# Part of an output projection moved from the tail into the attention, and another order of loads and stores in a row pass

## The edit

Of the eight row groups (j) of Wo, the first five of tiles 12 to 15 are now computed in the attention, in eight pairs of it, and added to x there (`wo_part`, `part_add`); the tail computes the other three. The bias of tile 15 is added earlier. In the row pass SyncE's turn is now: load x of tile it + 2, store tile it - 2, load W of turn it + 2; it was: store tile it - 3, load W, load x. A helper used by it, unchanged, is `by_columns`, which splits a matmul into two halves of 64 columns.

```diff
--- before.py
+++ after.py
@@ -291,6 +291,16 @@
 
     KIN = 12
     P0 = 141
+
+
+    PH = 5
+    PART = {P0 + 96: 30, P0 + 97: 31, P0 + 99: 24, P0 + 100: 25, P0 + 104: 26, P0 + 106: 27,
+            P0 + 112: 28, P0 + 113: 29}
+
+
+    def bo_count(k):
+        return 7 if k == TC - 1 else k + 1 + (k > 5)
+
     def d_tp(k):
         return pTb[:, 1024:2048] if k < KIN else pEb[:, 0:1024]
 
@@ -323,7 +333,7 @@
     bv = Sems(nc, "bv", "mm ev")
     pr = Sems(nc, "prep", "pj sq ce sp ss sg cl gr rt tr te wr rk rq nm vs")
     at = Sems(nc, "att", "al sg av g0 g1 ev")
-    wo = Sems(nc, "wo", "mm bo ev")
+    wo = Sems(nc, "wo", "mm bo ev pm pe")
     ffD = Sems(nc, "ffD", FFSEM + " he ld0 ld1 ld2 ld3 ld4 st0 st1 st2 st3 st4")
     ao_ld = (ao.ld0, ao.ld1, ao.ld2, ao.ld3, ao.ld4)
     ffB_st = (ffB.st0, ffB.st1, ffB.st2, ffB.st3, ffB.st4)
@@ -569,8 +579,10 @@
                 bo_add(k + 2)
             elif 3 <= k < KIN - 1:
                 bo_add(k + 1)
+                if k == 4:
+                    bo_add(TC - 1)
             elif k == KIN - 1:
-                for m in range(KIN, TC):
+                for m in range(KIN, TC - 1):
                     bo_add(m)
 
 
@@ -621,15 +633,17 @@
             load_x(k)
         for i in range(2):
             load_w(i)
-        for it in range(TC + 3):
-            if it >= 3:
-                k = it - 3
+
+
+        for it in range(TC + 2):
+            if XS <= it + 2 < TC:
+                load_x(it + 2)
+            if it >= 2:
+                k = it - 2
                 y.wait_ge(ffB.oe, k + 1)
                 y.dma_start(out=xrows(dxb1, k), in_=xrow(k)).then_inc(ffB_st[k % XS], 16)
             if it + 2 < TC:
                 load_w(it + 2)
-            if XS <= it + 2 < TC:
-                load_x(it + 2)
 
 
         def load_x1(k):
@@ -1150,7 +1164,7 @@
             return (by_columns if tc < KIN else t.matmul)(
                 ps, colT[:, T * j + 128 * tc:T * j + 128 * (tc + 1)],
                 Wb1[:, 1024 * j + 512 * nn:1024 * j + 512 * (nn + 1)],
-                start=(j == 0), stop=(j == HP - 1))
+                start=(j == (0 if tc < KIN else PH)), stop=(j == HP - 1))
 
 
 
@@ -1181,13 +1195,15 @@
                 if w < KIN:
                     t.wait_ge(wo.ev, 2 * w + 1)
                 else:
-                    t.wait_ge(ffD.oe, 2 * (w - 2))
+                    t.wait_ge(wo.pe, 2)
                 norm_tp(ffD.app, w - 1, xab, ffD.tp, d_tp(w - 1))
             if r == 5:
                 if w < KIN:
                     t.wait_ge(wo.ev, 2 * w + 2)
+                if w == KIN:
+                    t.wait_ge(wo.pe, 4)
                 if w == KIN + 1:
-                    t.wait_ge(ffD.oe, 2 * (w - 2))
+                    t.wait_ge(wo.pe, 6)
                 if 1 <= w <= KIN:
                     t.wait_ge(ffD.xe, w)
                     for dc in range(DC):
@@ -1203,6 +1219,25 @@
                 t.wait_ge(ffD.oe, 2 * (w - 2) + 1)
                 ffn_o_mm(w - 2, pF, 1, by_columns).then_inc(ffD.om, 1)
 
+
+        def wo_part(p):
+            w, nn = PART[p] // 2, PART[p] % 2
+            t.wait_ge(wo.pe, sum(q < p for q in PART))
+            if p == P0 + 96:
+                t.wait_ge(at.ev, 24 + PH)
+                t.wait_ge(ffD.oe, 2 * KIN - 4)
+            if p == P0 + 99:
+                t.wait_ge(ffD.xe, KIN)
+            if p == P0 + 104:
+                t.wait_ge(ffD.oe, 2 * KIN - 2)
+            if p == P0 + 112:
+                t.wait_ge(ffD.oe, 2 * KIN)
+            for j in range(PH):
+                mm = by_columns(pF, colT[:, T * j + 128 * w:T * j + 128 * (w + 1)],
+                                Wb1[:, 1024 * j + 512 * nn:1024 * j + 512 * (nn + 1)],
+                                start=(j == 0), stop=(j == PH - 1))
+            mm.then_inc(wo.pm, 1)
+
         t.wait_ge(ffB.oe, TC)
         t.wait_ge(pr.sq, PRE)
         scores(0)
@@ -1217,6 +1252,8 @@
                 kq_pair(p)
             elif p < P0 + 8 * (KIN + 2):
                 ff_pair((p - P0) // 8, (p - P0) % 8)
+            if p in PART:
+                wo_part(p)
         key_sums(32 * TC - 2)
         key_sums(32 * TC - 1)
 
@@ -1226,7 +1263,7 @@
                 if w >= KIN + 2:
                     t.wait_ge(wo.ev, f - 3)
                 ps = psab(w)[:, 512 * (f % 2):512 * (f % 2) + 512]
-                for j in range(HP):
+                for j in range(PH, HP):
                     mm = wo_mm(f, j, ps)
                 mm.then_inc(wo.mm, 1)
 
@@ -1249,6 +1286,7 @@
 
         t.wait_ge(at.sg, 32 * TC)
         t.wait_ge(at.ev, 32)
+        t.wait_ge(wo.pe, len(PART))
         wo_tile(12)
         wo_tile(13)
         tail_tp(12)
@@ -1461,9 +1499,16 @@
             ps = pF if w < KIN else psab(w)[:, 512 * nn:512 * (nn + 1)]
             v.wait_ge(wo.mm, f + 1)
             if nn == 0:
-                v.wait_ge(wo.bo, w + 1)
+                v.wait_ge(wo.bo, bo_count(w))
             xv = xdrow(w)[:, 512 * nn:512 * (nn + 1)]
             v.tensor_tensor(xv, ps, xv, ALU.add).then_inc(wo.ev, 1)
+
+        def part_add(p):
+            w, nn = PART[p] // 2, PART[p] % 2
+            v.wait_ge(wo.pm, sum(q <= p for q in PART))
+            v.wait_ge(wo.bo, bo_count(w))
+            xv = xdrow(w)[:, 512 * nn:512 * (nn + 1)]
+            v.tensor_tensor(xv, pF, xv, ALU.add).then_inc(wo.pe, 1)
 
         def d_apply(k):
             v.wait_ge(ffD.rt, k + 1)
@@ -1537,6 +1582,8 @@
             kq_pair(p)
             if P0 <= p < P0 + 8 * (KIN + 2):
                 ff_pair((p - P0) // 8, (p - P0) % 8)
+            if p in PART:
+                part_add(p)
         gated_sums(31)
```

## The computation

```python
x = x + attn_a(layernorm(x))          # circular binding; becomes one matrix per batch row
x = x + ffn(layernorm(x))             # 8 experts of rank 16, top 2
x = x + attn_b(x)                     # 16 heads of 64
x = x + ffn(layernorm(x))

# attn_b
q = l2norm(split_heads(x_norm @ Wq)); k = l2norm(split_heads(x_norm @ Wk))
v = split_heads(x @ Wv)
align = einsum('bhtd,bhsd->bhts', q, k)
resonance = sigmoid((align - THRESH) * SHARP)
modulation = resonance * gate_q[..., :, None] * gate_k[..., None, :]
collapse = einsum('bhts,bhsd->bhtd', modulation, v)
return collapse.transpose(0, 2, 1, 3).reshape(B, T, D) @ Wo + bo
# ffn
topw, sel = top_k(xs @ Wg, 2); cw = scatter of softmax(topw)
out = einsum('ter,erd->td', einsum('td,edr->ter', xs, A) * cw[..., None], B)
```

## Where the time went without the edit

| | before |
|---|---|
| median of 3 runs | 977.91 us (975.43 to 1002.46) |
| profiled execution, its own time | 977.64 us |
| span of the slowest core (others from 962.9 us) | 976.1 us |
| TensorE busy | 847.5 us (87%) |
| ScalarE busy | 661.1 us (68%) |
| VectorE busy | 397.3 us (41%) |
| GpSimd busy | 384.7 us (39%) |
| granted TensorE clock, cores | 0.962 to 0.973 |

### Its profile

The page is one execution under the profiler, slowest core; times in us unless marked ns, Lnnn a source line. Parts: engine busy times, 40 slices in busy tenths (PEclk is TensorE's granted clock), DMA queues, the critical chain, the costliest instruction groups (busy, mean ns, idle before and its releaser), DMA issues.

```text
span 976.1 us, 20015 instructions; the slowest of 8 cores (962.9 to 976.1 us)
## 1 busy us (share of the span) xinstructions
PE 847.5 (87%) x6382; PEld 363.0 (37%) x6382; DVE 397.3 (41%) x759; ACT 661.1 (68%) x736; POOL 384.7 (39%) x434
## 2 busy tenths in 40 slices
PE   4579995969989987879999999999989999999774
PEld 2345462424444443433333333333323333333232
DVE  5753110055556554033433243333334545545235
ACT  4641011224544544668999999999999999999932
POOL 3332200045555654385465646644432112212200
PEclk9999997988999999989999999999999999999987
DMA  6597506302544551044123215542241222132102
GB/s 218 156 166 90 22 33 184 75 23 65 132 148 142 163 172 45 2 109 100 46 57 89 74 48 98 124 115 67 73 132 34 82 93 98 66 107 84 72 22 87
DMA packets 40904, 90.59 MB, mean 93 GB/s; under 512 B 14563, under 2 KB 15331, under 8 KB 39782
## 3 DMA queue, kind: packets, MB, share of 16 engines
q1 hardware_dynamic: 24662, 77.75, 26.7%
q0 software_dynamic: 16144, 11.57, 8.8%
HBM read 82.63 MB, written 17.70 MB: 103 GB/s over the span
## 4 chain that ended last, share of the span: by engine, by line
PE 66%; issue 8%; DMA 7%; ACT 6%; DVE 6%; POOL 3%; DVEq 3%; SPq 1%; ACTq 0%; POOLq 0%
PE pP L724 14%; PE pP L1140 12%; PE pA L1124 4%; PE pP L1124 4%; PE pB L1124 4%; PE pA L929 4%; ACT xt L1681 3%; DMA xt<-x 3%; PE pP L864 3%; DVEq L1278 2%; PE pB L945 2%; PE pP L717 2%; PE pA L913 1%; PE pB L913 1%; PE pB L803 1%
## 5 line engine op out<-in xcount | busy, mean ns | idle before, releaser
L1681 ACT ACTIVATE xt<-pA 128x1024 bf16<-128x1024 f32 x171 | 180.8, 1057 | 9.3 <-PE pA L1124 8.5
L1681 ACT ACTIVATE xt<-pB 128x1024 bf16<-128x1024 f32 x171 | 180.6, 1056 | 6.8 <-PE pB L1124 6.2
L1681 ACT ACTIVATE xt<-pP 128x1024 bf16<-128x1024 f32 x170 | 179.5, 1056 | 6.4 <-PE pP L1124 5.7
L1140 PE MATMUL pP<-xt,act 128*64 128x512 bf16 x1024 | 161.3, 394 | 1.2 <-ACT xt L1681 1.2
L724 PE MATMUL pP<-fmA,Wb 128*64 128x512 bf16 x768 | 100.2, 381 | 7.6 <-issue 7.5
L502 POOL TENSOR_TENSOR rr<-rr,mhalf 128x16 f32<-128x16 f32 (+1 forms) x24 | 93.7, 3903 | 24.0 <-DVE graw L1409 15.2
L536 POOL TENSOR_TENSOR handle<-act 128x512 bf16<-128x512 bf16 x48 | 54.3, 1132 | 109.6 <-DVE act L1431 109.6
L1431 DVE TENSOR_SCALAR act<-pP,qkb 128x512 bf16<-128x512 f32 x48 | 36.0, 751 | 105.1 <-PE pP L724 105.1
L1124 PE MATMUL pB<-act,act 64*128 64x512 bf16 x342 | 66.5, 384 | 8.6 <-ACT xt L1681 5.6
L1140 PEld LDWEIGHTS pP<-xt,act 128*64 128x64 bf16 x1024 | 36.7, 108 | 96.8 <-issue 96.8
L1124 PE MATMUL pA<-act,act 64*128 64x512 bf16 x342 | 66.7, 385 | 6.8 <-ACT xt L1681 5.0
(11 more groups left out here) (201 smaller groups left out, 1274.6 us busy)
## 6 DMA issues: line engine op xcount, KB each, us to landing
xt<-x SPq DMA_DIRECT2D x32, 512.0 KB, 5.8
xb<-xt SPq DMA_DIRECT2D x16, 512.0 KB, 6.9
xt<-rn SPq DMA_DIRECT2D x16, 512.0 KB, 6.0
xt<-rn SPq DMA_DIRECT2D x32, 256.0 KB, 3.9
scf<-rn SPq DMA_DIRECT2D x64, 128.0 KB, 3.1
xt<-xb SPq DMA_DIRECT2D x12, 512.0 KB, 3.7
y<-xt SPq DMA_DIRECT2D x12, 512.0 KB, 2.7
act<-bWk SPq DMA_DIRECT2D x8, 512.0 KB, 4.8
```

The costliest lines, as they stand in the source:

```text
L1140: mm = t.matmul(pS[64 * a:64 * a + 64, :], act1[:, 1024 * sc + 128 * hp + 64 * a: 1024 * sc + 128 * hp + 64 * (a + 1)], RB[:, 1024 * (i % ...
L1681: s.activation(RB[:, 1024 * (i % 4):1024 * (i % 4) + 1024], score_ps(i)[:], AF.Sigmoid, bias=-THRESH * SHARP, scale=SHARP).then_inc(at.sg, 1)
```

## Timing with the edit

The edit saved 0.71% of the run time.

| | before | after |
|---|---|---|
| median | 977.91 us | 971.29 us |
| ratio, 95% interval | | 0.9929 [0.9902, 0.9955] |
| span of the slowest core, profiled execution | 976.1 us | 968.4 us |
| mean span of the eight cores, profiled execution | 970.2 us | 964.1 us |

A forecast was written before the change was run, and what follows sets the result against it. TensorE and ScalarE were taken to set the row pass, TensorE the filler pairs, and remaining chained work the tail. 5 + 6.5 - 2.5 = 9 us off 977.9 gave 969 us, 8 times in 10 between 962 and 976.

The forecast's parts named there:

- 5 us from the row pass: Row pass: of 16.6 us of VectorE's waits for x, about 11 turns times 0.46 us, 5 us, come back.
- 6.5 us from the tail: Tail: 40 of 64 Wo matmuls leave, 8.6 to 13.3 us of TensorE, but other work stays, so 6.5 us gained.
- 2.5 us lost at the end of the attention: End of the attention: eight pairs with fillers, each 0.36 us over ScalarE, less buffering, plus bank conflicts, cost about 2.5 us.
- x came late because its load stood behind the load of W: Row pass: W's load waits for a GpSimd copy; with x first, x comes nearly a turn earlier.
- most of the wait wouldn't come back: Row pass: TensorE and ScalarE then set the pace at 10.82 us a turn, so most of 16.6 us isn't given back.
- 0.36: End of the attention: TensorE needs 2.2 us in a pair with a filler, 0.36 us over ScalarE's 1.81 us.
- VectorE's adds and statistics stay: Tail: VectorE's eight adds and four statistics remain, as do tile 12's chain and four feed-forward turns, holding the gain to 6.5 us.
- The predicted way to no gain: Row pass paced by GpSimd and TensorE anyway, fillers stalling and late bias costing 8 us, tail giving 5; ends at 981 us.

## Looking back

### Why the prediction was right in direction and size, and where its terms were off

The main cause of the 7 us (977.91 to 971.29 us, ratio 0.9929) is two independent gains. In the row pass the load of x no longer stands behind a load of W that waits for GpSimd: with this new order of SyncE alone the kernel took 0.9963 of the time before. And 40 of the 64 Wo matmuls of the tail now run in the attention, where they cost less than the tail gains: with this alone it took 0.9957. The product is 0.992. The prediction said 969 us, as 5 us from the row pass, 6.5 us from the tail and 2.5 us lost at the end of the attention.

**Row pass: the mechanism was right, the size read from one core.** The prediction said that x came late because its load stood behind the load of W, which waits for a GpSimd copy. With only the two loads swapped, VectorE's waits for x (15.3 to 20.8 us on each core before) went to zero and the stretch from the first to the last add took 162.1 us in the mean of eight cores, as with the whole new order (162.0 to 162.4 us); with only the store moved they stayed at 15.4 to 21.5 us and the stretch took 166.5 us. So it is the place of x behind W, not the store. SyncE issued its loads and stores in program order here, and a wait ahead held what stood behind it: in the row pass before it waited 14 times for GpSimd's fold, 171.4 us in all, 47.7 us of it once at the start. The Trainium skill (DMA: Bandwidth & Descriptors, Issuing engines are not separate DMA queues) says that starting DMAs from several engines saves only the sequencer's own time for issuing them. Here what held x was a wait on the issuing engine and not its issuing time, and swapping two lines on one engine was enough; no run here put x on another engine.

The prediction was right too that most of the wait wouldn't come back: before, the add waited 16.6 us for x and 64.9 us for TensorE on the slowest core, after it 71.3 us for TensorE alone; a turn is 10.8 to 10.9 us, set by TensorE and ScalarE. But the 5 us was read from that core, the one with the longest row pass (169.2 us against 162.5 to 165.7 on the others). In the mean of the eight cores the stage gave 2.3 us. It varied in the old order: two other traced kernels with x behind W took 165.9 and 166.5 us in the mean, where the one before took 164.3, and five with x ahead took 161.9 to 162.4 us.

The time with the new order alone moved by 3.6 us (1.8 to 5.6), more than the 2.3 us, because the metric is the slowest core. Over 20 executions of the kernel before and 8 with the new order alone, the mean span of the cores fell from 970.9 to 968.8 us, and the slowest core lay 6.0 us above that mean before and 4.0 us with the new order. The long cores have long row passes: in the three traces with x behind W (before, the Wo move alone, the store moved alone) the longest row pass was 169.2, 171.5 and 170.2 us, each time on the slowest core of the chip. With x ahead no core of five kernels was above 163.4 us. So it is shown that the old order makes long cores and the new one doesn't. What makes a core long is only argued. The sum of the waits for x doesn't tell them apart: on the core of 171.5 us it was 14.4 us, the least of its eight. Chance in the landing of x (loads and stores of x took 5.2 to 9.5 us to land) and the clock may draw it out: that core had 27.3 us at the low clock between the first add and the attention, against 16.2 to 21.7 us on the seven others.

**End of the attention: the direction right, the size a little high.** Predicted 2.5 us lost; the last three blocks took 43.8 us before and 45.5 us after, the same on all eight cores, 1.7 us. The chain of waits after the change, in the turn of tile 12 (start, us, what):

```profile
895.47 1.04 ACT xt L1728
...
897.58 1.08 PE pP L738 x10
...
899.75 1.20 PE pP L738 x10
...
903.77 1.19 PE pP L738 x10
...
906.06 1.19 PE pP L738 x10
...
911.50 1.04 ACT xt L1728
```

TensorE, not ScalarE, sets the pace here: two neighbouring fillers start 2.17 and 2.29 us apart, where ScalarE needs 1.81 us for the pair. Over the first four such pairs the attention lost 1.4 us, 0.35 us a pair, as estimated with 0.36. The other four stand with lighter pairs around them and lost 0.3 us together. The prediction charged them almost like the first.

**Tail: mis-sized, about 4 us and not 6.5.** The tail went from 39.45 to 35.52 us in the mean, 3.9 us, though 40 matmuls of 0.22 us at full clock, 8.6 us, had left it. (Three other traced kernels with the old tail took 40.1 to 40.3 us and one with the new tail 35.8 us, so over all of them the gain is 4.4 us.) Two things took the rest. The first was in the prediction: VectorE's adds and statistics stay. Its busy time in the tail is 20.9 us before (core 3) and 20.7 us after (core 6), with 49 instructions in both, and taking 16 of the 24 remaining Wo matmuls away as well gave only 1.0 us (34.5 us). The second was missing: with less work TensorE rests more, and its clock falls. It stood at 1.2 GHz for 12.8 us of the tail before (14.9 to 16.2 us in the three others), for 17.9 us after, and for 27.9 us with the 16 matmuls taken away too. With extra matmuls that nobody reads in TensorE's gaps, the low clock went to 1.6 us and the new tail took 33.8 us, so 1.7 us of it were lost to the clock. The old tail lost something to the clock too, and no run raised its clock, so the share of the extra low clock in the missing 2.6 us is an estimate from cores with like clocks: with 11.7 to 13.1 us of it the old tail took 38.7 to 39.8 us (six cores) and the new one, with 11.8 us, 34.4 us (one core), 4.3 to 5.4 us apart and not 3.9. That makes the clock 0.4 to 1.5 of the missing 2.6 us. The Trainium skill (Trainium Architecture — The Big Picture, What this means for kernel authors) says that TensorE runs at 1.2 or 2.4 GHz depending on recent activity; the traces agree, a granted clock of 0.69 in a tail of 36.1 us and 0.96 in one of 33.75 us with more matmuls.

**All three terms were too large, and the sum came near partly by luck.** By time the kernel won 6.6 us where 9 us were predicted. The stages of the two traces give less, -2.3 + 1.7 - 3.9 = -4.6 us in the mean of the cores: the two gains were 2.7 and 2.6 us too high, the loss 0.8 us. What brought the time nearer stood in no term of the sum. The slowest core came 2.0 us nearer to the mean, and it was in the 5 us only because that was read from the slowest core. The mean spans of the two traces differ by more than the stages, 970.2 - 964.1 = 6.1 us, for the body of the attention was 1.9 us shorter. That the change shortens the body isn't shown: the two parts alone showed 0.6 and 1.0 us there, four kernels that have the Wo move lay between 458.9 and 462.2 us and four without it between 459.0 and 461.4 us, and single cores between 454 and 466 us. The predicted way to no gain (fillers that stall by 8 us, a late bias) didn't happen: the last three blocks show 1.7 us on every core.

### What to carry to other kernels

Where one engine issues transfers in order, put the transfer that the critical engine waits for ahead of one that waits for a slow engine, and ask for each wait in the queue what stands behind it; 15 to 21 us of load waits went with two lines swapped. Read the size of a stage's gain from all cores, not from the slowest, whose stages hold its bad luck, and count apart what a change does to the distance between the slowest core and the mean, which the metric sees: here 6.0 us became 4.0. When work leaves a tail that is a chain of waits, count what the other engines keep, and look at TensorE's clock there: each time matmuls were taken out of this tail it was low for longer.

### What the runs showed of the hardware

- Matmuls without use can shorten a stage. The tail took 33.8 us with them and 35.5 us without, with 1.6 and 17.9 us at the low clock. The same shows between cores that run the same kernel, the one after: 34.4 us with 11.8 us at the low clock, 36.1 us with 22.1 to 22.4 us on three others.
- The last three blocks of the attention took the same time on all eight cores to 0.1 us (45.5 us), while the body before them varied by 7.5 us between cores that run the same program (457.9 to 465.4 us before). What makes it vary was not looked into.
